# Sum products ahead of the mixing matrix, and idle identity products around two waits of TensorE

### What is the reference?

```python
x = x + L0_ffn(L0_cond(x))
x = x + L1_ffn(L1_cond(x))
x = x + L2_ffn(L2_cond(x))
x = x + L3_ffn(L3_cond(x))

# L1_ffn, per token, n = 4 streams of 128
H_res = sinkhorn_log(x_norm @ W_res.T + H_res_base)      # 50 rounds
H_res = (1 - g) * I + g * H_res
y = einsum('nc,n->c', x_streams, H_pre) @ W_branch
out = einsum('ij,jc->ic', H_res, x_streams) + einsum('c,n->nc', y, H_post)

# L2_ffn: base product, plus low-rank experts weighted by softmax(q . k)
# L3_cond: each element is quantised by the level that its size falls into
```

### What does the change do?

The eight products that bring `mixed` into the sums of group 0's streams 2 and 3 (two streams, four tiles) are taken out of `update1` and issued before it, behind the waits for the folded weights and for `mixed`. They start the accumulation in two PSUM banks, which `update1` continues with the products of `part`. Twenty products of the identity by itself into bank 4 follow them; the results are overwritten. In group 1's `update2` six more such products, into bank 7, come between the turn of `hid2` and the wait for `hidT_done`.

```diff
+            def keep_busy(n, where):
+                for _ in range(n):
+                    pe.matmul(bank[where][:, 0:P], ident[:], ident[:], start=True, stop=True)
+
+            def update1_ahead():
+                pe.wait_ge(fold2_done, FOLDS)
+                for k, i in enumerate(UPD1_ORDER[0][:NS - NS_DVE[0]]):
+                    for t in range(T):
+                        pe.wait_ge(y_spread, t + 1)
+                        pe.matmul(bank[UPD1_BANKS[0][k]][:, t * P:(t + 1) * P], mixed[:, 0, t, i, :], ident[:], start=(t == 0), stop=False)
+
             def update1(g):
-                pe.wait_ge(fold2_done, FOLDS)
...
                             pe.wait_ge(part_done, (m * T + t + 1) * NS)
-                            last = product(dst, [(mixed[:, g, t, i, :], ident[:])] + [(part[m][:, t, j, :], ident[:]) for j in range(NS)])
+                            for j in range(NS):
+                                last = pe.matmul(dst, part[m][:, t, j, :], ident[:], start=False, stop=(t == T - 1 and j == NS - 1))
...
                 turn(2, g, 128)
+                if g:
+                    keep_busy(6, 7)
                 pe.wait_ge(hidT_done[2], g + 1)
...
+            update1_ahead()
+            keep_busy(20, 4)
             update1(0)
             gate2(0)
```

### What did one profiled run look like?

The page is one execution under the profiler, slowest core; times in us unless marked ns, Lnnn a source line. Parts: engine busy times, 40 slices in busy tenths (PEclk is TensorE's granted clock), DMA queues, the critical chain, the costliest instruction groups (busy, mean ns, idle before and its releaser), DMA issues. The chain is left out here.

```text
span 317.7 us, 4442 instructions
## 1 busy us (share of the span) xinstructions
PE 275.3 (87%) x1328; PEld 155.6 (49%) x1328; DVE 259.0 (82%) x1070; ACT 116.6 (37%) x271; POOL 53.2 (17%) x91
## 2 busy tenths in 40 slices
PE   0899999939999999945989999968999997687895
PEld 0454445414576574525964744438474443453461
DVE  0248811888899999999999889999999999878656
ACT  1011224182225944217401010007376786655500
POOL 8200000000000000000000000007454675690000
PEclk9997999978999999995999999996999997999999
DMA  5931690000000000000000000000000000372006
GB/s 159 285 106 26 241 368 0 2 2 0 0 2 1 0 1 2 1 0 0 1 2 0 0 3 1 0 0 0 0 3 0 1 0 0 103 230 68 3 0 264
DMA packets 8120, 14.91 MB, mean 47 GB/s; under 512 B 3240, under 2 KB 3384, under 8 KB 7712
## 3 DMA queue, kind: packets, MB, share of 16 engines
q1 hardware_dynamic: 6480, 11.84, 10.7%
q0 software_dynamic: 1328, 2.78, 3.3%
q10 hardware_dynamic: 288, 0.01, 0.0%
HBM read 9.38 MB, written 2.10 MB: 36 GB/s over the span
## 5 line engine op out<-in xcount | busy, mean ns | idle before, releaser
L1108 DVE RECIPROCAL sk_r<-sk_s 128x16 f32<-128x16 f32 x196 | 42.3, 238 | 2.3
L1104 DVE TENSOR_REDUCE sk_s<-Pm 128x16 f32<-128x64 f32 x196 | 42.0, 237 | 2.3
L1112 DVE TENSOR_TENSOR Pm<-Pm,sk_r 128x64 f32<-128x64 f32 x196 | 38.8, 221 | 2.4
L367 POOL TENSOR_SCALAR w_base<-c,d_inv 128x512 f32<-128x512 f32 x4 | 3.2, 793 | 205.8 <-DVE c L1209 205.8
L451 PE MATMUL bank<-w,X 128*128 128x512 f32 x64 | 33.0, 646 | 0.0
L488 PE MATMUL bank<-w_ffn,w_base 128*128 128x512 f32 (+1 forms) x96 | 32.4, 488 | 0.0
L593 PE MATMUL bank<-X,fold_base 128*128 128x512 f32 x64 | 28.8, 592 | 0.0
L564 PE MATMUL bank<-fold_base,X 128*128 128x512 f32 x64 | 28.4, 592 | 0.0
L994 DVE TENSOR_TENSOR X<-bank,X 128x512 f32<-128x512 f32 x16 | 10.5, 689 | 18.0 <-PE bank L384 18.0
L488 PEld LDWEIGHTS bank<-w_ffn,w_base 128*128 128x128 f32 x96 | 15.5, 191 | 13.7 <-issue 13.4
L827 ACT ACTIVATE bank<-l,thr_up 128x512 f32<-128x512 f32 x28 | 18.9, 682 | 6.0 <-DVE l L1225 5.8
(11 more groups left out here) (218 smaller groups left out, 484.3 us busy)
## 6 DMA issues: line engine op xcount, KB each, us to landing
w_ffn<-in_w_ffn SPq DMA_DIRECT2D x1, 2304.0 KB, 10.3
out_x<-c SPq DMA_DIRECT2D x8, 256.0 KB, 2.2
X<-in_x SPq DMA_DIRECT2D x4, 256.0 KB, 6.3
X<-in_x SPq DMA_DIRECT2D x1, 1024.0 KB, 10.2
w<-in_w POOLq DMA_DIRECT2D x1, 1024.0 KB, 9.2
w_base<-in_w_base SPq DMA_DIRECT2D x1, 1024.0 KB, 4.8
mixed<-w_base SPq DMA_DIRECT2D x16, 64.0 KB, 2.8
mixed<-w_base POOLq DMA_DIRECT2D x16, 64.0 KB, 2.4
```

What stands on the lines that cost most here:

```text
L1104: dve.tensor_reduce(sk_s[:, g], src, X_AXIS, ALU.add).then_inc(sk_step[g], 1)
L1108: dve.reciprocal(sk_r[:, g], sk_s[:, g]).then_inc(sk_step[g], 1)
L1112: dve.tensor_tensor(Pm[:, g], Pm[:, g], sk_r[:, g].unsqueeze(2 if by_col else 3).broadcast_to([P, T, NS, NS]), ALU.mult).then_inc(sk_step[ ...
```

### How fast was the old version?

| What | Value |
|---|---|
| median of 3 runs | 319.66 us (318.98 to 321.62) |
| the profiled execution, and its span | 319.47 us, 317.7 us |
| VectorE (DVE) busy | 259.0 us, 82% |
| TensorE (PE) busy | 275.3 us, 87% |
| PE busy and granted clock, 143 to 146 us | 0.00 us, 0.50 |
| PE busy and granted clock, 146 to 149 us | 2.66 us, 0.50 |
| PE busy and granted clock, 152.6 to 158 us | 5.40 us, 1.00 |
| PE granted clock, 218 to 220 us | 0.50 |
| PE granted clock, 272.4 to 276.1 us | 1.00 |
| DVE on the chain that ended last | 13% of the span |
| first `update2` of group 1 on DVE (L1209) | starts at 270.77 us |

### Faster or slower?

The kernel now needs 1.6% more time.

| What | Before | After |
|---|---|---|
| median of 4 runs | 319.36 us (318.98 to 321.62) | 325.55 us (323.83 to 326.70) |
| ratio of after to before | | 1.016, 95% interval 1.011 to 1.021 |
| the profiled execution, and its span | 319.47 us, 317.7 us | 324.44 us, 322.7 us |
| VectorE (DVE) busy | 259.0 us | 259.5 us |
| TensorE (PE) busy | 275.3 us | 283.5 us |

The change makes the kernel slower by 1.1 to 2.1%. Executions of one kernel differ by several us here, those of the kernel before too (317.63 to 325.26 us in a later series on one chip), and the ratios leave out those that lie more than 1.5% above the fastest.

A forecast was written before the change was run, and what follows sets the result against it. VectorE's in-order list was taken to set the pace, with no slack behind the routing; 319.66 + 2 + 2 would be 323.7, but about 2.7 of these 4 us were taken: 322.4 us, range 319.3 to 324.8.

The forecast's parts named there:

- Nobody waits for the moved products: At group 0's stream sums: VectorE sets the pace, so eight products fewer on TensorE shorten a queue nobody waits for.
- the clock at the gate products: Before group 0's gate products: TensorE idles about 4 us, not 1.17; clock falls, routing starts 1.4 to 2.5 us late.
- The spread products: Behind group 1's w2_out products: after 4 us of idling, mostly half clock makes them cost 1.4 to 3 us more.
- the discount: Over both stretches: the clock need not fall at both in each execution, so about 2.7 of 4 us are taken.
- the two prices: Late routing behind group 0's gate products and slower spread products: 2 us each, which would give 323.7 us.
- The price after a pause: For group 0's gate products, read from group 1's: 6.43 us against 3.94 after such a pause.
- the idle products open the first pause: At group 0's sums: idle products bridge 139 to 146, lifting part sums from half clock; TensorE through by about 156.5.

### Why was the prediction right, and where it was off?

- **Nobody waits for the moved products: right.** The prediction said that VectorE's own list, not TensorE, decides when the mixed streams are added to X. VectorE's additions start when its own short steps end, 157.86 us before and 158.09 after, in an execution that was 0.24 us behind already ahead of the change. TensorE was through 2.6 us sooner (156.70 against 159.28) and nothing came of it.
- **Main cause: the clock at the gate products. Right, shown by filling the pause.** The prediction said that TensorE, done sooner, would idle about 4 us and that the clock would fall. TensorE idled 3.96 us ahead of the gate products instead of 1.17; the granted clock fell to 0.50, which is 1.2 GHz, the gate products took 6.74 us instead of 3.94, and VectorE, which had not waited there, waited 2.62 us. With fourteen idle products in this pause alone they took 3.95 us again, and the median went from 324.27 to 321.14 us on the same chip. With this pause and the later one filled the kernel took 320.57 us, ratio 1.001 (0.996 to 1.007) to the kernel before, although it issued 28 products more than the change. So the added products cost nothing of their own that the times show; the pauses did. The Trainium skill says in "TensorE: Matmul & The Clock Gate", section "What's actually happening", that the default state is throttled and that activity releases it; the trace agrees, with 0.50 from 160.5 to 163 us, right behind the pause, and 1.00 from 167 us on.
- **The spread products: the price came, but the cause given for it is not shown.** The prediction had the six late products speed up group 1's w2_out products, which VectorE takes only later anyway, and so open a pause of 4 us ahead of the spread products, which lie on the chain that ended last. In the whole change it went so: the w2_out products took 3.70 us instead of 5.40, the pause grew from 2.33 to 4.02 us, and the spread products took 5.34 us instead of 3.67. But they lost without the six products too: 5.27 us behind a pause of 2.35 us with these six alone taken out of the change, and 5.37 us behind one of 4.01 us with the eight moved products and no idle ones. The six by themselves, put into the kernel before, gave spread products of 6.56 us in the profile, while the time rose by only 0.7% (0.2 to 1.2%). So they can open this pause, but the loss at this place comes without them as well, and what each part of the change adds to it stays open.
- **The term that was mis-sized: the discount.** The prediction put the two prices at 2 us each and then cut their sum to 2.7 us, because the clock need not fall at both places each time. In the profiled execution it fell at both, for 2.7 + 1.7 us, and the ratio of 1.016 makes 5.1 us of 319.36. The forecast of 322.4 us was low: the measured median of 325.55 lies above the range's top of 324.8, and the ratio times the 319.66 us that the sum started from gives just that top. All four profiles of kernels with the eight products moved and the pause ahead of the gate products unfilled show slow gate products (6.51 to 6.79 us) and slow spread products (5.27 to 5.37 us). The reason for the cut still has something in it: one of the four executions with the eight products moved and no idle ones took 319.68 us, the others 324.5 to 324.7, and the kernel before took 325 us in some executions itself. Where the clock fell in the one of 319.68 us and in those of the kernel before is not shown: no profile of them stands on record.
- **The price after a pause was read from a stretch of another kind.** The prediction took group 1's gate products, 6.43 us, as the price after a pause of 4 us. They came behind two shorter pauses, 2.40 and 1.83 us, with 0.66 us of products between. The price came out close all the same, at 6.74 us, so this part of the sum was in part luck.
- **A step that failed: that the idle products open the first pause.** The prediction had them lift the sums to full clock, and so end them early. With the eight products moved and no idle product at all, the sums started at half clock and still took 9.35 us, the pause was 3.96 us, and three of four executions took 324.5 to 324.7 us. ScalarE's 9.46 us for its products set the pace: TensorE was through 2.09 us behind ScalarE with the idle products and without, and 4.91 us behind it in the kernel before. Without the idle products the clock was back sooner than before the change (0.89 against 0.50 from 149 to 152 us); how much of the catching up is due to that and how much to the eight products fewer was not separated.

### What carries over to other kernels?

An engine that finishes earlier ahead of a fixed wait only idles longer. On TensorE that can cost more than the work saved: here a pause of 4 us turned 3.94 us of gate products into 6.7. Before work is moved or idle products are put somewhere, see which pause they leave behind, and whether the work after that pause is waited for. Idle products right ahead of the products on the chain undid the loss here; they made nothing faster than the kernel before (ratio 1.001).

### What did the runs show of the hardware that was not expected?

- A pause of 2.35 us was enough for the clock to fall in one execution (spread products 5.27 us, with the six late products taken out of the change), and one of 2.33 us was not in another (3.67 us, the kernel before). In both, the w2_out products ahead of the pause had taken 5.40 us. The length of the last pause alone does not tell whether the clock falls.
- Two short pauses with little work between them left half clock too. In the profile before, 0.66 us of products behind a pause of 2.40 us are all that stands ahead of group 1's gate products, which come after a further 1.83 us and take 6.43 us; the granted clock is 0.50 from 218 to 220 us:

```profile
213.11 0.66 PE L542 MATMUL bank<-ident,mixed 128*128 128x128 f32 x4 [2.40 <-DVE mixed L1132]
```

- The kernel before ranged from 317.63 to 325.26 us on one chip. Its six executions of 324.61 us and more have a mean granted clock of 0.931, its eleven of up to 321.75 us one of 0.952 to 0.957.
- The profile of one execution is one draw: in the profile of the kernel with both pauses filled, VectorE began group 0's additions at 160.78 us instead of 157.86, and TensorE's granted clock was 0.50 from 56 to 66 us, which no edit touches and where the profile before has 1.00 (it has 0.50 from 68 to 72 us).
